# Local attention block: the outputs' copy two exponentials earlier, the second half's layer norm moved from step 1 to steps 2 and 3

## The edit

On ScalarE the copy of the outputs stands behind two of the second row of eight exponentials, and no longer behind four. In step 1 TensorE begins with unit 0's key projection and ends with unit 0's values; the mask's conversion on VectorE goes behind the rotations of the queries. The layer norm of the second half leaves step 1: mean, centring and squares stand at the end of step 2, the variance near the head of step 3, spread, product and output at its end, and GpSimd takes the power in place of the eleven small VectorE operations. Its wide PSUM tile is now `line_bank`.

```diff
@@ -213,7 +213,7 @@
     def vector_rstd(self, dve, n, small):
         nc = self.nc
         link = Links(dve, self.links)
-        link.start(n * LN_LINKS)
+        link.start((n - 1 if n > 1 else n) * LN_LINKS)
         dve.wait_ge(self.var_ready, START + n + 1)
         link(nc.vector.tensor_scalar(self.var[:, :], small, EPS, None, ALU.add))
         newton_rsqrt(nc, link, self.rstd[:, :], self.var[:, :], self.tmp[:, :])
@@ -712,7 +712,7 @@
 
 
         later_ln = LayerNorm(nc, ctx, "loc_ln", const)
-        later, ln_wide, ln_small = slice(CH, SEQ), mixed[:, 0, :], line_bank[:, 0:4]
+        later, ln_wide, ln_small, exponent4 = slice(CH, SEQ), line_bank[:, :], line_bank[:, 0:4], sb("exponent4", [P, 4])
 
         mem, mask_ready, mods_ready, seam_ready = sem("mem"), sem("mask_ready"), sem("mods_ready"), sem("seam_ready")
         hs_ready, qk_ps, sq_ready, rot = sem("hs_ready"), sem("qk_ps"), sem("sq_ready"), sem("rot")
@@ -729,7 +729,7 @@
         ff_ps, gelu_ready, hidden_ready, y_ps, xa_done = sem("ff_ps"), sem("gelu_ready"), sem("hidden_ready"), sem("y_ps"), sem("xa_done")
         links, nlinks = sem("links"), sem("nlinks")
         var_in = sem("var_in")
-        passed, x_ready = sem("passed"), sem("x_ready")
+        passed, x_ready, later_var = sem("passed"), sem("x_ready"), sem("later_var")
 
         next_ln, wh, next_wide, next_small = LayerNorm(nc, ctx, "loc_next_ln", const), const["wh"], scored[:, 0, :], scored[:, 1, 0:4]
         last_unit = lambda u, k: u is not None and u.n == TOTAL - k
@@ -737,7 +737,7 @@
 
         SWAP, VMOVE = 16 * 2, 16 * 6
         NEWTON = 9
-        MEMSETS = 4
+        MEMSETS = 5
         KEYS, QUERIES = 0, 1
 
         def moved(eng, u):
@@ -815,7 +815,7 @@
 
             tokens(Unit(0))
             memsets = ((kr[1][:, :, UNIT:UNIT + WIN], 0.0), (vodd[1][:, 1, :], 0.0),
-                       (exponent[:, :], -0.5), (xbu[0][DH:P, 0:1], 0.0))
+                       (exponent[:, :], -0.5), (exponent4[:, :], -0.5), (xbu[0][DH:P, 0:1], 0.0))
             assert len(memsets) == MEMSETS
             for k, (view, value) in enumerate(memsets):
                 nc.gpsimd.memset(view, value).then_inc(mem, 1)
@@ -863,6 +863,10 @@
 
             def step(at):
                 key_tail(at(2))
+                if at(1) is not None and at(1).n == 2:
+                    pool.wait_ge(later_var, START + 1)
+                    own_wait(pool, passed)
+                    nc.gpsimd.tensor_tensor(later_ln.rstd[:, :], later_ln.var[:, :], exponent4[:, :], ALU.pow).then_inc(later_ln.rstd_ready, 1)
                 inverse_deviations(at(6))
                 widen_key_scales(at(2))
                 halves_across(KEYS, at(1))
@@ -874,9 +878,7 @@
 
         @block.tensor
         def _(pe):
-            later_ln.tensor_mean(pe, 1, x[:, later], ln_wide, 0)
             pe.wait_ge(consts, START + 16 * CONSTS)
-            pe.wait_ge(mask_ready, START + 1)
 
             def loaded(ready, u):
 
@@ -1045,6 +1047,8 @@
                         after(pe, h_ready, at(7).n)
                         vacated(pe, ((oT_ready, at(5), 1, 1), (hidden_ready, at(8), NFB, NFB)))
                     hidden(at(7))
+                if at(1) is not None and at(1).n == 2:
+                    later_ln.tensor_var(pe, 1, ln_small)
                 ln_mean(at(6))
                 norms_across(at(2))
                 scores(at(3), 0)
@@ -1075,13 +1079,10 @@
 
                     project(KEYS, 0, at(1))
                     project(KEYS, 1, at(1), (wo_ready, at(5)))
-                    if at(1).n == 0:
-                        later_ln.tensor_var(pe, 1, ln_small)
                 else:
                     loaded(wo_ready, at(5))
                 early_values = at(4) is None
-                if early_values and at(2) is not None:
-                    loaded(wv_ready, at(2))
+                if early_values and at(2) is not None and at(2).n:
                     vacated(pe, ((v_ready, at(3), 1, 1),))
                     values(at(2), False)
                 if at(5) is not None:
@@ -1099,8 +1100,8 @@
                         vacated(pe, ((sq_ready, at(1), 4, half + 1),))
                         project(QUERIES, half, at(1), (wv_ready, at(2)) if half and not early_values else None)
                     if at(1).n == 0:
-                        later_ln.tensor_spread(pe, 1, ln_wide)
-                        pe.wait_ge(later_ln.normed_ready, START + 2)
+                        loaded(wv_ready, at(1))
+                        values(at(1), False)
                 elif at(2) is not None:
                     loaded(wv_ready, at(2))
                 if at(2) is not None and not early_values:
@@ -1111,6 +1112,12 @@
                         after(pe, key_wide_ready, at(2).n)
                     vacated(pe, ((exp_ready, at(3), 2, 2),))
                     spread(at(2))
+                if at(1) is not None and at(1).n == 1:
+                    later_ln.tensor_mean(pe, 1, x[:, later], ln_wide, 0)
+                    pe.wait_ge(mask_ready, START + 1)
+                if at(1) is not None and at(1).n == 2:
+                    later_ln.tensor_spread(pe, 1, ln_wide)
+                    pe.wait_ge(later_ln.normed_ready, START + 2)
                 if last_unit(at(7), 4):
                     pe.wait_ge(x_ready, START + UPS // 2)
                     next_ln.tensor_mean(pe, 2, x[:, 0:CH], next_wide)
@@ -1125,7 +1132,6 @@
         def _(act):
             act.wait_ge(mem, START + MEMSETS)
             act.wait_ge(mods_ready, START + 1)
-            later_ln.scalar_squares(act, 1)
 
             def square(i, half, u):
                 if u is None:
@@ -1217,12 +1223,14 @@
                 exponentials(0, (5, 7), at(3))
                 square(KEYS, 1, at(1))
                 exponentials(0, (7, PAIRS), at(3))
-                exponentials(1, (0, PAIRS // 2), at(3))
+                exponentials(1, (0, 2), at(3))
                 outputs_out(at(4))
-                exponentials(1, (PAIRS // 2, PAIRS), at(3))
+                exponentials(1, (2, PAIRS), at(3))
                 square(QUERIES, 0, at(1))
                 square(QUERIES, 1, at(1))
-                if at(1) is not None and at(1).n == 0:
+                if at(1) is not None and at(1).n == 1:
+                    later_ln.scalar_squares(act, 1)
+                if at(1) is not None and at(1).n == 2:
                     later_ln.scalar_out(act, 1, [(slice(0, DH), xa[0:DH, later]), (slice(DH, P), xa[DH:P, CH + 1:SEQ + 1])], mods[:, 0:1])
                 values_out(at(2))
                 if at(6) is not None:
@@ -1244,11 +1252,7 @@
             link(ins)
             dve.sem_inc(mods_ready, 1)
             dve.wait_ge(mem, START + MEMSETS)
-            later_ln.vector_centre(dve, 1, x[:, later], ln_wide)
             dve.wait_ge(consts, START + 16 * CONSTS)
-            nc.vector.tensor_copy(mask[:, :, :].rearrange("p c j -> p (c j)"), weights.mask32[:, 0:BPS * 2 * WIN])
-            nc.vector.tensor_copy(mask_rows[:, :], weights.mask32[:, BPS * 2 * WIN:]).then_inc(mask_ready, 1)
-            dve.wait_ge(mask_ready, START + 1)
             nlink = Links(dve, nlinks)
 
             def rotate_cos(i, half, u):
@@ -1404,9 +1408,15 @@
                 ins.then_inc(x_ready, 1)
 
             def step(at):
+                if at(1) is not None and at(1).n == 3:
+                    dve.wait_ge(later_ln.out_ready, START + 2)
+                    dve.sem_inc(xa_done, UNITS // 2)
                 centre(at(6))
                 gated(at(7))
                 ln_var(at(6))
+                if at(1) is not None and at(1).n == 2:
+                    dve.wait_ge(later_ln.var_ready, START + 2)
+                    nc.vector.tensor_scalar(later_ln.var[:, :], ln_small, EPS, None, ALU.add).then_inc(later_var, 1)
                 norms_in(at(2))
                 newton_guess(at(2))
                 maxima(0, at(3))
@@ -1417,8 +1427,6 @@
                 for half in range(2):
                     rotate_cos(KEYS, half, at(1))
                     rotate_sin(KEYS, half, at(1))
-                if at(1) is not None and at(1).n == 0:
-                    later_ln.vector_rstd(dve, 1, ln_small)
                 residual(at(5))
                 newton_round(1, at(2))
                 newton_round(2, at(2))
@@ -1426,13 +1434,15 @@
                     rotate_cos(QUERIES, half, at(1))
                     rotate_sin(QUERIES, half, at(1))
                 if at(1) is not None and at(1).n == 0:
-                    later_ln.vector_normed(dve, 1, ln_wide, mods[:, 1:2], 0)
-
-                    dve.wait_ge(later_ln.out_ready, START + 2)
-                    dve.sem_inc(xa_done, UNITS // 2)
+                    nc.vector.tensor_copy(mask[:, :, :].rearrange("p c j -> p (c j)"), weights.mask32[:, 0:BPS * 2 * WIN])
+                    nc.vector.tensor_copy(mask_rows[:, :], weights.mask32[:, BPS * 2 * WIN:]).then_inc(mask_ready, 1)
                 scale_keys(at(2))
                 reciprocals(at(3))
```

(6 more changed lines are left out.)

## What the kernel has to compute

```python
x = x + ga * _L0_attn_ref(h, ...)                 # full attention, 1024 tokens
h = _layernorm(x, axis=-1) * (1 + cb) + sb        # the layer norm whose second half moves
x = x + gb * _L0_ffn_ref(h, ...)

def _L0_ffn_ref(x, ...):
    for i in range(6):
        x = attn_layer(shift_tokens(x), ...) + x  # 16 heads of 64, windows of 32 tokens
        x = ffn_layer(shift_tokens(x), ...) + x
    return x

def attn_layer(x, Wqkv, qs, ksc, Wo):
    q, k, v = jnp.split(x @ Wqkv, 3, -1)
    q, k = l2norm(q) * qs, l2norm(k) * ksc
    ...                                           # rotary tables on q and k
    # per window: softmax(8 q k' + mask) v over this window and the one before
    return out @ Wo
```

## Baseline

| what | us |
|---|---|
| kernel, median of 3 runs (lowest, highest) | 1072.8 (1059.06, 1075.47) |
| the profiled execution, its span | 1059.76, 1058.0 |
| TensorE, VectorE, ScalarE busy in the span | 969.5 (92%), 799.3 (76%), 802.8 (76%) |
| 250 to 750 us: TensorE, VectorE, ScalarE busy | 493.93, 411.31, 432.73 |
| 78 to 98, 98 to 116, 116 to 134, 134 to 152 us: TensorE busy | 12.45, 14.95, 14.03, 17.51 |
| layer norm of the second half: centring, squares, product on VectorE or ScalarE | 0.69, 0.63, 0.74 |
| its two copies into xa on ScalarE | 1.45 |
| ScalarE's copy of the norms (tile nT) in steps 2, 3 and 4 starts at | 95.56, 107.06, 120.84 |

### Its profile

One profiled execution on the slowest core, in us unless ns is written; L12 is line 12 of the kernel. 1 busy time (PEld: TensorE's weight loads), 2 busy tenths in 40 slices (PEclk: granted clock), 3 DMA queues, 4 the chain that ended last, 5 costly groups with the idle time before them and its releaser, 6 DMA issues. The chain is left out here.

```text
span 1058.0 us, 45206 instructions; the slowest of 8 cores (1051.1 to 1058.0 us)
## 1 busy us (share of the span) xinstructions
PE 969.5 (92%) x18960; PEld 787.8 (74%) x18960; DVE 799.3 (76%) x2020; ACT 802.8 (76%) x2344; POOL 354.4 (34%) x415
## 2 busy tenths in 40 slices
PE   6986799999999999999999999999999999968547
PEld 4675678888888888888888888787878787757221
DVE  2776878888888887878787878787888888744653
ACT  2762769888888888888888888888888888874412
POOL 0003444343433434343434343434252524200033
PEclk9898999999999999999999999999999999997655
DMA  8303554545453645463646454635453535300000
GB/s 250 108 2 87 116 120 82 119 103 125 94 119 85 132 108 112 90 136 88 134 90 135 92 114 111 133 91 111 94 110 76 108 77 105 80 22 1 0 1 10
DMA packets 37644, 99.72 MB, mean 94 GB/s; under 512 B 9888, under 2 KB 11040, under 8 KB 37312
## 3 DMA queue, kind: packets, MB, share of 16 engines
q0 software_dynamic: 15360, 50.34, 26.1%
q1 hardware_dynamic: 22080, 46.49, 16.0%
HBM read 21.04 MB, written 0.26 MB: 20 GB/s over the span
## 5 line engine op out<-in xcount | busy, mean ns | idle before, releaser
L1155 ACT ACTIVATE loc_probs<-loc_scored,loc_ebias,loc_rnorm 128x64 f32<-128x64 f32 x768 | 301.1, 416 | 3.2 <-DVE loc_ebias L1325 3.2
L892 PE MATMUL loc_projected<-loc_hs,loc_wqk 128*128 128x128 f32 x1536 | 194.3, 280 | 3.7 <-DVE loc_mask_rows L1250 1.8
L892 PEld LDWEIGHTS loc_projected<-loc_hs,loc_wqk 128*128 128x128 f32 x1536 | 180.7, 193 | 8.5 <-issue 6.4
L853 POOL COPY loc_key_wide<-loc_rnorm 128x1024 f32<-128x1024 f32 x48 | 49.8, 1038 | 393.4 <-DVE loc_rnorm L1302 393.4
L1155 ACT ACTIVATION_READ_ACCUMULATOR loc_probs<-loc_scored,loc_ebias,loc_rnorm 128x1 f32 x768 | 167.2, 218 | 0.0
L1272 DVE SCALAR_TENSOR_TENSOR loc_msin<-loc_projected,loc_params,loc_tab 128x512 f32<-128x512 f32 x192 | 142.4, 742 | 0.0
L1136 ACT ACTIVATE loc_sq<-loc_projected 128x512 f32<-128x512 f32 x192 | 112.0, 623 | 39.8 <-DVE loc_msin L1272 39.8
L1315 DVE TENSOR_TENSOR loc_kr<-loc_ks,loc_scored 128x1024 f32<-128x1024 f32 x48 | 58.6, 1221 | 66.5 <-PE loc_scored L921 66.5
L992 PE MATMUL loc_line_bank<-loc_oT,loc_wo 128*128 128x128 f32 x768 | 100.9, 286 | 4.9 <-DVE xa L1391 4.8
L956 PE MATMUL loc_mixed<-loc_wv,loc_hs 128*64 128x512 f32 x384 | 93.0, 605 | 11.8 <-ACT loc_oT L1181 11.7
L992 PEld LDWEIGHTS loc_line_bank<-loc_oT,loc_wo 128*128 128x128 f32 x768 | 92.0, 196 | 8.7 <-issue 3.7
(11 more groups left out here) (265 smaller groups left out, 1884.9 us busy)
## 6 DMA issues: line engine op xcount, KB each, us to landing
loc_ks<-loc_msin POOLq DMA_DIRECT2D x96, 256.0 KB, 4.1
loc_qr<-loc_msin POOLq DMA_DIRECT2D x96, 256.0 KB
loc_veven<-loc_vodd SPq DMA_DIRECT2D x192, 64.0 KB
loc_veven<-loc_vodd SPq DMA_DIRECT2D x96, 128.0 KB
loc_wqk<-wqk_dram SPq DMA_DIRECT2D x12, 512.0 KB, 4.4
loc_wv<-wv_dram SPq DMA_DIRECT2D x6, 512.0 KB, 4.0
loc_wo<-wo_dram SPq DMA_DIRECT2D x6, 512.0 KB, 4.2
loc_tab<-tables_dram SPq DMA_DIRECT2D x1, 2048.0 KB, 10.2
```

Of the source, the lines that this page charges most:

```text
L892: ins = nc.tensor.matmul(projected[:, half, (p % 4) * UNIT:(p % 4 + 1) * UNIT], wqk[u.layer % 2][:, 1 - i, p * P:(p + 1) * P], hs[u.n % 3] ...
L1155: ins = nc.scalar.activation(probs[u.odd][:, p, hp, :], scored[:, hp, p * 2 * WIN:(p + 1) * 2 * WIN], ACT.Exp, bias=ebias[u.odd][:, k:k + ...
```

## On the chip

Change in run time: -1.0%.

| | us |
|---|---|
| before, median of 20 runs (lowest) | 1063.05 (1059.06) |
| changed kernel, median of 20 runs (lowest) | 1052.95 (1048.76) |
| ratio of after to before | 0.9897, 95% interval 0.9868 to 0.9925 |
| forecast | 1056, range 1046 to 1068; about 7.5 us less than before |

The kernel became faster by 1.0% (0.8% to 1.3%), about 11 us by the ratio; that is within 2%. The profiled execution of the changed kernel took 1052.14 us with a span of 1050.3 us.

A forecast was written before the change was run, and what follows sets the result against it. TensorE was taken to bound the steady local block: 0.21 us less in each of 48 steps gives about -10 us. With about +2.5 us at the start that is about -7.5 us: 1056 us, range 1046 to 1068.

The forecast's parts named there:

- The main cause: Steady local block: TensorE's wait for the outputs' copy, 0.21 us a step, goes; 48 steps give about 10 us.
- Saturation: Steady step: the whole 0.21 us goes and not more, since TensorE is then the limit.
- No new wait on ScalarE: Steady step: the outputs' copy starts at about 517.34, still after the weighted sums; the last exponential ends where it ended.
- the way to the other side: Copies reach ScalarE before the weighted sums end, holding its exponentials; start's loss 8 us: about 1078 us; over 2% slower 0.03.
- The new start: First steps of the local block: -4.2, +1.7 and +5 us, in sum about 2.5 us slower.
- The 4.2 us: Start: waits for the masks (1.82 us) and layer norm's product (2.89 us) go; norms begin about 4 us sooner.
- the 1.7 us of step 2: Step 2: the squares, now ahead of the values' copy on ScalarE, hold the norms' copy about 1.7 us.
- The 5 us: End of step 3: TensorE waits for the late product; output and values' copy precede the norms' copy, about 5 us later.

The follow-up runs named there:

- the new start alone: The changed kernel with the outputs' copy put back behind four exponentials of the second row: 1064.94 us, ratio to before 0.9989 (0.9939 to 1.0039).

## Looking back

### Why the prediction was right, and where it was off

**The main cause: TensorE's wait for the outputs' copy in each steady step. Right.** The kernel became faster because ScalarE now copies the weighted sums out of PSUM (the outputs' copy) before TensorE wants their place for the values. The prediction was that TensorE is the limit of the steady part, that its only idle time there (6.0 us in 500 us, 0.21 us a step) is the wait of the values' matmuls for that copy, and that a copy 0.77 us sooner removes it all and not more: about 10 us. The time from the first to the last copy of the transposed probabilities, which spans 47 steps, fell from 825.4 to 816.4 us, and the waits for the outputs' copy from 11.7 us in all to 2.1 us. With the outputs' copy moved alone the kernel took 1051.49 us against 1062.74, a ratio of 0.9854 (0.9727 to 0.998), and that stretch was 10.0 us shorter: this is the whole gain.

**Saturation. Right.** The prediction said that 0.21 us is to be had, though the copy starts 0.77 us sooner. With the copy moved by one exponential (0.385 us) instead of two, the stretch was 814.5 us, the same as the 815.4 with two.

**No new wait on ScalarE. Right, by the margin forecast.** The start of the copy was put at 517.34 in a step where TensorE turned to the queries at 516.95. In the changed kernel it follows that by 0.39 us and without idling. The danger named as the way to the other side is real: with the copy ahead of all eight exponentials ScalarE idled 0.40 us a step, TensorE 0.39 us, and the kernel took 1078.02 us (ratio 1.0117, 0.9998 to 1.0235), with that stretch 13 us longer than before.

**The new start. The sign was most likely right, the loss 1 to 2 us instead of 2.5, and that the sum came near is in part luck.** The forecast for moving the second half's layer norm out of step 1 was a gain of 4.2 us at the head of step 2, a loss of 1.7 in step 2 and of 5 at the end of step 3: +2.5 us. The traces of the two kernels show, as medians of the cores, 3.75 us gained, 0.2 lost by the norms' copy of step 3, 4.3 lost from there to the copy of step 4, and 1.3 lost on the way to the first transposed probabilities: +2.0 us. Against the four traces that have the old start (before and the three kernels in which only the outputs' copy was moved) it is +1.0 us. In the median span over all cores the new start alone cost 0.9 us (1056.5 against 1055.6), and on top of the moved copy 2.4 us (1047.4 against 1045.05). The terms, one by one:
- The 4.2 us hold where the clock does not interfere. On the cores whose granted clock was 1.00 from the block's start to this point (four of before, two of the changed kernel), the first copy of the norms came at 13.9 and at 9.7 us after the block's first VectorE copy.
- The mis-sized one is the 1.7 us of step 2. The squares of the layer norm and the values' copy do stand ahead of the norms' copy on ScalarE (starts at 101.15, 101.69 and then 102.59 us), though TensorE was done with the norms at 101.25, so the delay is 1.3 us. But unit 0's values, 1.94 us of TensorE, had left this same step, and the queries' projection came sooner. The two nearly cancel and leave 0.2 us; the forecast counted only the delay.
- The 5 us, measured as 4.3, were put down to TensorE's wait and ScalarE's queue together. Both wait for VectorE's product (2.85 and 3.60 us). With the product ahead of the reciprocals and the normalisation, the norms' copy came 1.1 us sooner; with ScalarE's output moved behind that copy it came 0.4 us sooner. The late product is what holds; behind it ScalarE's queue ended 0.44 us after TensorE's norms (121.04 against 120.60 us).
- The clock was not in the forecast. On the profiled core of the changed kernel the granted clock was 0.50 (1.2 GHz) from about 115.5 to 125.7 us; before, from 119 to 125 us, it was 1.00 (2.4 GHz). The norms there took 1.94 us instead of 1.08, the scores 2.06 instead of 1.57 and the transposes of the probabilities 1.76 instead of 1.10. The last two make 1.15 of the 1.5 us by which the way from the norms' copy to the first transposed probabilities was longer on these two cores (1.3 by the medians). The fall is not new with this start: in the four traces that have the old start it shows at this place on 20 of 32 cores (norms that took over 1.4 us), in the changed kernel on all 8. Nor did the wait for the product bring it about alone, since it came 0.3 us before that wait began at 115.81, while TensorE worked, behind an earlier wait of 2.41 us for the exponentials.

The changed kernel, its windows, and in the last line a window of before (us, then busy time of PE, PEld, DVE, ACT and POOL, then the granted clock, the DMA share and GB/s):

```profile
112.00:114.00 2.00, 0.00 (x0) 0.00 (x0) 1.81 (x3) 2.00 (x13) 2.00 (x4) 1.00 0.17 33
114.00:115.40 1.40, 1.19 (x11) 1.22 (x12) 0.09 (x1) 1.04 (x3) 1.40 (x4) 1.00 0.97 181
115.60:118.00 2.40, 0.21 (x1) 0.00 (x0) 2.37 (x4) 0.00 (x0) 1.79 (x2) 0.50 1.01 189
118.00:124.00 6.00, 4.57 (x159) 3.36 (x163) 1.17 (x4) 2.63 (x4) 0.42 (x1) 0.50 0.37 76
124.00:128.00 4.00, 4.00 (x67) 3.71 (x53) 3.02 (x8) 1.88 (x6) 0.00 (x0) 0.79 0.38 85
...
119.00:125.00 6.00, 5.60 (x187) 4.73 (x185) 4.74 (x11) 2.33 (x5) 3.40 (x3) 1.00 0.94 177
```

By the Trainium skill (TensorE: Matmul & The Clock Gate, "What's actually happening") TensorE's clock is gated to one of two levels, half and full rate, by how busy the engine has been, and activity releases it. The traces agree: 0.50 behind the two waits of 2.41 and 2.85 us, and 1.00 from 250 to 750 us of before, where TensorE was busy for 493.93 of 500 us.

**The total. Nearly.** The forecast was 7.5 us less; the ratio gives 10.9 us (8.0 to 14.0). The traces of the two account for 9.0 less 2.0, about 7 us, as the two profiled executions do (1059.76 and 1052.14 us). With the new start alone the ratio to before was 0.9989 (0.9939 to 1.0039), which is compatible with a loss of 2 us and with a small gain. The ratio goes by the slowest core of each execution, and that one scatters (before from 1059.06 to 1075.47 us). The median span over all cores fell from 1055.6 us (11 executions, taken with the experiments) to 1047.4 (19 of the changed kernel), 8.2 us, close to the forecast. So the other 2.7 us lie in how far the slowest core stands above the rest, and that was not explained.

**The time itself.** 1056 us was forecast and 1052.95 measured. The forecast stands on a level of before of about 1063.5 us, taken from three times between 1059.06 and 1075.47 whose median was 1072.8; over 20 runs the median was 1063.05. So the point was off by the size of the gain and not by the level, and that the level was met was luck with so few times.

### What to carry to other kernels

When one engine is busy for 98% or more of a steady step, look at the one wait that is left to it and at who releases it: a copy moved past one short instruction on another, less busy engine gave 1% here, and moving it past the second gave nothing. Such a copy has a window with two ends. Too late, the next user of the buffer waits; too early, the copying engine itself idles and its later results come late. Both ends can be read from the timeline (the end of the producer, the start of the consumer) before anything is moved.

Work taken from the fill steps of a pipeline and put into later fill steps is not free because those show idle engines: if the bounding engine has to wait there in program order for its result, as TensorE did for 2.85 us, the gain made earlier (3.75 us here) is given back. Count both what leaves a step and what enters it. One trace of such a stage is not enough to size a loss of 1 or 2 us: with the same old start the first transposed probabilities came between 43.6 and 45.1 us in four executions.

### What the runs showed of the hardware beyond expectation

Short waits can cost TensorE more than their length, though not every time. On core 2 of the changed kernel it waited 2.41 us, worked 1.6 us and waited 2.85 us. The granted clock fell to 0.50 during that short work and rose again at about 125.7 us, after TensorE had worked without a pause since 121.36. In those 10.2 us the 32 matmul records of the norms took 1.94 us against 1.08 at a clock of 1.00. With the second wait cut to 1.52 us, by the product moved ahead of the reciprocals, the clock on core 4 still fell, and the norms took 1.93 us. On core 0 of before, with waits of 1.18 and 1.88 us in the same stage, it stayed at 1.00, and the norms took 1.08 us.

The power on GpSimd took 1.05 us for 128x4 elements. It replaces ten of the eleven small VectorE operations, which ran from 87.97 to 89.91 us, about 1.9 us; the eleventh, the addition of epsilon, stays on VectorE (0.16 us). In the steady step before, the same operation on 128x1 took 0.57 us. The power on 128x4:

```profile
103.27 1.05 POOL L869 TENSOR_TENSOR loc_ln_rstd<-loc_ln_var,loc_exponent 128x4 f32<-128x4 f32 x1 [0.91 <-DVE loc_ln_var L1419]
```

A delay of 0.40 us on an engine that idles about 2.4 us a step in other places was not absorbed. With the outputs' copy ahead of all eight exponentials each step was 0.49 us longer than with it behind two (23 us over 47 steps), 0.39 of it TensorE's new wait. The waits of ScalarE in 28 steps show why. Those ahead of the copy, for the transposed probabilities and for the keys' squares, stayed as they were (33.7 and 16.6 us before, 33.7 and 16.5 then). Only the wait behind the last exponential, at the gelu, shrank (15.7 to 6.7 us), and that is too late for TensorE, which waits for the last exponential.
